# Partner rows of a rotary embedding: second projection replaced by an exchange product

### What does this kernel compute?

```python
x = x + _L0_xattn_ref(_layernorm(x, axis=-1), ctx_1024, ctx_1024, ...)

def apply_rope(x):                       # x: B, H, S, d with d = 16
    half = d // 2
    ang = pos[:, None] * freqs[None, :]
    cos, sin = (jnp.cos(ang), jnp.sin(ang))
    x1, x2 = (x[..., :half], x[..., half:])
    return jnp.concatenate([x1 * cos - x2 * sin, x1 * sin + x2 * cos], axis=-1)

q = (query @ q_w.T + q_b).reshape(B, S_q, H, d).transpose(0, 2, 1, 3)
k = (key @ k_w.T + k_b).reshape(B, S_k, H, d).transpose(0, 2, 1, 3)
v = (value @ v_w.T + v_b).reshape(B, S_k, H, d).transpose(0, 2, 1, 3)
q = apply_rope(q) * d ** (-0.5)
k = apply_rope(k)
```

### Which lines change?

The second projection is gone. TensorE makes one projection for each unit, ScalarE adds the bias and copies it to SBUF (`plain`). GpSimd multiplies `plain` by the cosines (`turned`), VectorE by the sines (`other`). TensorE then multiplies `other` by a 128x128 matrix of zeros and ones that exchanges each row with its partner row, into another bank of the ring, and VectorE adds `turned` to that bank (`whole`). The table of sines is permuted so that it can be applied ahead of the exchange. The cutting into three parts stays as it was. The exchange products of units 2 and 3 are made in the next batch's pass. Two weight matrices and two biases are no longer loaded, and the exchange matrix is. The order of the work on every engine is new.

```diff
@@ -167,15 +167,21 @@
 
 def project_context(nc, d):
 
-    JOBS = ["R0a", "R0b", "R1a", "R1b", "W0", "W1", "R2a", "R2b", "R3a", "R3b"]
-    NJOB = len(JOBS)
     RING = 6
     UNITS = 4
     BUFS = 4
-
-    def job(name, n):
-
-        return NJOB * n + JOBS.index(name)
+    JOBS = []
+    for n in range(BATCH):
+        JOBS += [("R", n, 0), ("R", n, 1)]
+        if n > 0:
+            JOBS += [("X", n - 1, 2), ("X", n - 1, 3)]
+        JOBS += [("W", n, 0), ("W", n, 1), ("X", n, 0), ("X", n, 1), ("R", n, 2), ("R", n, 3)]
+    JOBS += [("X", BATCH - 1, 2), ("X", BATCH - 1, 3)]
+    NUMBER = {what: k for k, what in enumerate(JOBS)}
+
+    def job(kind, n, u):
+
+        return NUMBER[kind, n, u]
 
     with ExitStack() as ctx:
         s = Space(nc, ctx, "ctxp")
@@ -183,11 +189,12 @@
         tbank = [s.ps(f"tbank{i}", [P, 512]) for i in range(KC)]
         ctxT = [s.sb(f"ctxT{i}", [P, KC, SQ]) for i in range(BUFS)]
         x_in = [s.sb(f"x{i}", [P, QT, D]) for i in range(BUFS)]
-        w = {k: s.sb(k, [P, KC, D]) for k in ("wk0", "wk0p", "wv0", "wq0", "wq0p")}
-        b = {k: s.sb(k, [P, KC]) for k in ("bk0", "bk0p", "bq0", "bq0p")}
+        w = {k: s.sb(k, [P, KC, D]) for k in ("wk0", "wv0", "wq0")}
+        b = {k: s.sb(k, [P, KC]) for k in ("bk0", "bq0")}
         bv0 = s.sb("bv0", [P, 2, D])
         cos, sin = s.sb("cos", [P, SQ]), s.sb("sin", [P, SQ])
         ident = s.sb("ident", [P, P])
+        partner = s.sb("partner", [P, P])
         ZROWS = 8
         zero = [s.sb(f"zero{i}", [P, ZROWS, XROW]) for i in range(2)]
         dump = s.sb("dump", [P, EXPERTS * SLOTS // P])
...
@@ -217,9 +225,10 @@
         rows_done, rows_out = s.sem("rows_done"), s.sem("rows_out")
         whole_done, high_done, rest_done, mid_done, low_done = (
             s.sems(k, UNITS) for k in ("whole_done", "high_done", "rest_done", "mid_done", "low_done"))
+        plain_done, turned_done, other_done = (s.sems(k, UNITS) for k in ("plain_done", "turned_done", "other_done"))
         parts_out = [s.sems(f"parts_out{i}", UNITS) for i in range(2)]
         v0_out = s.sems("v0_out", 2)
-        CONSTS = 5 + 4 + 2 + 2 + 1
+        CONSTS = 3 + 2 + 2 + 2 + 2
 
         block = ctx.enter_context(nc.Block())
 
...
@@ -299,11 +309,10 @@
                 pool.wait_ge(dump_set, k + 1)
                 pool.dma_start(d["xbuf"].rearrange("(p r) f -> p r f", p=P)[:, rows, :], t[:, :, :]).then_inc(xbuf_zeroed[k % 2], 16)
 
-            def add(n, u):
-                pool.wait_ge(read, job(f"R{u}b", n) + 1)
-                if n > 0:
-                    pool.wait_ge(rest_done[u], n)
-                nc.gpsimd.tensor_tensor(whole[u][:, :], turned[u][:, :], other[u][:, :], ALU.add).then_inc(whole_done[u], 1)
+            def times_cos(n, u):
+                pool.wait_ge(plain_done[u], n + 1)
+                at_least(pool, whole_done[u], n)
+                nc.gpsimd.tensor_tensor(turned[u][:, :], plain[u][:, :], cos[:, :], ALU.mult).then_inc(turned_done[u], 1)
 
             def low(n, u):
                 pool.wait_ge(mid_done[u], n + 1)
@@ -315,15 +324,17 @@
             pool.dma_start(d["ones1"].rearrange("(p f) -> p f", p=P), ones[:, :]).then_inc(ones_out, 16)
             power(1)
             ZEROS = EXPERTS * SLOTS // P // ZROWS
+            pool.wait_ge(const_in, 16 * CONSTS)
             for n in range(BATCH):
-                add(n, 0)
+                times_cos(n, 0)
+                times_cos(n, 1)
+                if n + 2 < BATCH:
+                    power(n + 2)
                 if n > 0:
                     low(n - 1, 2)
-                add(n, 1)
-                if n > 0:
                     low(n - 1, 3)
-                if n + 2 < BATCH:
-                    power(n + 2)
+                times_cos(n, 2)
+                times_cos(n, 3)
                 low(n, 0)
                 low(n, 1)
                 if n == 0:
...
@@ -341,6 +350,15 @@
 
         @block.scalar
         def _(act):
+            def read_plain(n, u):
+                bias_of, c = "bk0" if u < 2 else "bq0", u % 2
+                j = job("R", n, u)
+                act.wait_ge(full, j + 1)
+                at_least(act, turned_done[u], n)
+                at_least(act, other_done[u], n)
+                nc.scalar.activation(plain[u][:, :], bank[j % RING][:, :], ACT.Identity,
+                                     bias=b[bias_of][:, c:c + 1]).then_inc(plain_done[u], 1)
+
             def high(n, u):
                 act.wait_ge(whole_done[u], n + 1)
                 if n >= 2:
@@ -355,23 +373,29 @@
                 for c in range(KC):
                     act.wait_ge(t_full, KC * n + c + 1)
                     if n >= 2:
-                        act.wait_ge(full, job("R3b", n - 2) + 1)
+                        act.wait_ge(full, job("R", n - 2, 3) + 1)
                     nc.scalar.copy(xnT[n % 2][:, c, :], tbank[c][:, :]).then_inc(t_read, 1)
 
             read_turned(0)
+            act.wait_ge(const_in, 16 * CONSTS)
             for n in range(BATCH):
-                high(n, 0)
+                read_plain(n, 0)
+                read_plain(n, 1)
                 if n > 0:
+                    high(n - 1, 2)
+                    high(n - 1, 3)
                     mid(n - 1, 2)
-                high(n, 1)
-                if n > 0:
                     mid(n - 1, 3)
-                mid(n, 0)
                 if n + 1 < BATCH:
                     read_turned(n + 1)
+                high(n, 0)
+                high(n, 1)
+                read_plain(n, 2)
+                read_plain(n, 3)
+                mid(n, 0)
                 mid(n, 1)
-                high(n, 2)
-                high(n, 3)
+            high(BATCH - 1, 2)
+            high(BATCH - 1, 3)
             mid(BATCH - 1, 2)
             mid(BATCH - 1, 3)
 
@@ -405,24 +429,22 @@
                 nc.vector.tensor_tensor(rest[u][:, :], whole[u][:, :], parts[n % 2][u][:, 0, :],
                                         ALU.subtract).then_inc(rest_done[u], 1)
 
-            def turn(n, u):
-
-                kb, kp = ("bk0", "bk0p") if u < 2 else ("bq0", "bq0p")
-                c = u % 2
-                if n > 0:
-                    dve.wait_ge(whole_done[u], n)
-                for side, to, bias_of, table in (("a", turned, kb, cos), ("b", other, kp, sin)):
-                    j = job(f"R{u}{side}", n)
-                    dve.wait_ge(full, j + 1)
-                    nc.vector.scalar_tensor_tensor(
-                        out=to[u][:, :], in0=bank[j % RING][:, :], scalar=b[bias_of][:, c:c + 1],
-                        in1=table[:, :], op0=ALU.add, op1=ALU.mult).then_inc(read, 1)
+            def times_sin(n, u):
+
+                dve.wait_ge(plain_done[u], n + 1)
+                nc.vector.tensor_tensor(other[u][:, :], plain[u][:, :], sin[:, :], ALU.mult).then_inc(other_done[u], 1)
+
+            def add(n, u):
+                j = job("X", n, u)
+                dve.wait_ge(full, j + 1)
+                dve.wait_ge(turned_done[u], n + 1)
+                nc.vector.tensor_tensor(whole[u][:, :], bank[j % RING][:, :], turned[u][:, :], ALU.add).then_inc(whole_done[u], 1)
 
             def values(n):
                 if n >= 2:
                     dve.wait_ge(v0_out[n % 2], 16 * (n // 2))
                 for t in range(2):
-                    j = job(f"W{t}", n)
+                    j = job("W", n, t)
                     dve.wait_ge(full, j + 1)
                     nc.vector.tensor_tensor(v0[n % 2][:, 2 * t:2 * t + 2, :],
                                             bank[j % RING][:, :].rearrange("p (i f) -> p i f", i=2), bv0[:, :, :],
@@ -433,32 +455,46 @@
                 centre(n)
             dve.wait_ge(const_in, 16 * CONSTS)
             for n in range(BATCH):
-                turn(n, 0)
+                times_sin(n, 0)
+                times_sin(n, 1)
+                if n > 0:
+                    add(n - 1, 2)
+                    add(n - 1, 3)
+                if n + 2 < BATCH:
+                    measure(n + 2)
+                values(n)
                 if n > 0:
                     rest_of(n - 1, 2)
                     rest_of(n - 1, 3)
-                if n + 2 < BATCH:
-                    measure(n + 2)
-                turn(n, 1)
-                rest_of(n, 0)
-                values(n)
+                add(n, 0)
+                add(n, 1)
                 if n + 2 < BATCH:
                     centre(n + 2)
+                rest_of(n, 0)
                 rest_of(n, 1)
                 if n == 0:
                     dve.wait_ge(mask_in, 16)
                     nc.vector.tensor_scalar(bias[:, :], mask[:, :], 0.0, MASKED, ALU.is_equal, ALU.mult).then_inc(rows_done, 1)
                     nc.vector.tensor_scalar(keep[:, :], mask[:, :], 0.0, None, ALU.not_equal).then_inc(rows_done, 1)
-                turn(n, 2)
-                turn(n, 3)
+                times_sin(n, 2)
+                times_sin(n, 3)
+            add(BATCH - 1, 2)
+            add(BATCH - 1, 3)
```

(70 more changed lines are left out.)

### Where does the old version spend its time?

One profiled execution on the slowest core, in us unless ns is written; L12 is line 12 of the kernel. 1 busy time (PEld: TensorE's weight loads), 2 busy tenths in 40 slices (PEclk: granted clock), 3 DMA queues, 4 the chain that ended last, 5 costly groups with the idle time before them and its releaser, 6 DMA issues. The chain is left out here.

```text
span 5122.6 us, 93678 instructions
## 1 busy us (share of the span) xinstructions
PE 4649.7 (91%) x28272; PEld 2747.2 (54%) x28272; DVE 3684.4 (72%) x8553; ACT 2763.2 (54%) x5099; POOL 1262.1 (25%) x996
## 2 busy tenths in 40 slices
PE   8979997997689999999999999999997902999999
PEld 4536655876344444444444444444443702898898
DVE  6768876663858888888888888888884821655564
ACT  2225552222328777777777777777774100444443
POOL 5630002221711110110110111011001355454544
PEclk9989998998879999999999999999997855999999
DMA  6766654222863333244333334333313654333332
GB/s 215 228 183 188 188 154 129 77 67 90 250 134 68 59 66 76 59 79 79 57 67 70 71 63 79 77 51 70 64 36 87 193 165 149 66 63 83 63 66 35
DMA packets 326891, 520.51 MB, mean 102 GB/s; under 512 B 50000, under 2 KB 242863, under 8 KB 324192
## 3 DMA queue, kind: packets, MB, share of 16 engines
q1 hardware_dynamic: 294816, 461.48, 36.8%
q0 software_dynamic: 28208, 51.82, 4.7%
q10 hardware_dynamic: 3360, 0.98, 0.1%
HBM read 254.97 MB, written 179.55 MB: 85 GB/s over the span
## 5 line engine op out<-in xcount | busy, mean ns | idle before, releaser
L1185 DVE TENSOR_REDUCE full_peak<-full_item 128x1 f32<-128x512 f32 (+2 forms) x3392 | 2026.4, 655 | 342.7 <-PE full_item L1247 332.1
L1161 ACT ACTIVATE full_prob<-full_score 128x512 f32<-128x512 f32 (+1 forms) x3328 | 1745.3, 602 | 407.5 <-PE full_score L1257 391.4
L1247 PE MATMUL full_item<-full_kst,full_qst 49*128 49x512 f32 (+1 forms) x4096 | 1173.5, 404 | 9.5 <-DMA full_kst<-full_high 5.2
L1257 PE MATMUL full_score<-full_qst,full_kst 51*128 51x512 f32 (+1 forms) x3328 | 1030.0, 434 | 6.3 <-issue 5.5
L1247 PEld LDWEIGHTS full_item<-full_kst,full_qst 49*128 49x128 f32 x4096 | 619.9, 188 | 605.1 <-DVE full_peak L1185 540.2
L1267 PE MATMUL full_value<-full_prob,full_vaug 128*17 128x512 f32 x6656 | 881.5, 602 | 0.9 <-ACT full_raw L1149 0.5
L1257 PEld LDWEIGHTS full_score<-full_qst,full_kst 51*128 51x128 f32 (+1 forms) x3328 | 506.5, 183 | 370.1 <-ACT full_prob L1161 294.9
L1100 POOL TENSOR_TENSOR full_low<-full_low,full_keep 128x1601 f32<-128x1601 f32 x32 | 115.9, 3623 | 2014.3 <-ACT full_low L1135 2014.3
L2541 ACT ACTIVATE moe_h<-moe_hbank,moe_b 128x384 f32<-128x384 f32 (+1 forms) x320 | 199.9, 625 | 433.3 <-PE moe_hbank L2628 396.8
L2638 PE MATMUL moe_ybank<-moe_w_both,moe_h_high 128*128 128x512 f32 x1088 | 384.0, 397 | 0.0
L2575 DVE TENSOR_TENSOR moe_h_low<-moe_h,moe_h_high 128x384 fp32r<-128x384 f32 (+1 forms) x320 | 194.3, 618 | 211.3 <-ACT moe_h_high L2531 206.0
(11 more groups left out here) (270 smaller groups left out, 6706.5 us busy)
## 6 DMA issues: line engine op xcount, KB each, us to landing
full_kst<-full_high SPq DMA_DIRECT2D x256, 200.1 KB
full_ctxT<-in_ctxT SPq DMA_DIRECT2D x16, 1601.0 KB
full_kst<-full_low SPq DMA_DIRECT2D x128, 200.1 KB
win_qst<-scratch_q SPq DMA_DIRECT2D x384, 64.0 KB, 3.1
full_qst<-scratch_q SPq DMA_DIRECT2D x384, 64.0 KB
scratch_xbuf<-ctxp_zero POOLq DMA_DIRECT2D x17, 1032.0 KB, 7.7
scratch_attn<-win_raw SPq DMA_DIRECT2D x64, 256.0 KB, 2.2
scratch_q<-open_parts SPq DMA_DIRECT2D x64, 256.0 KB, 3.7
```

Source lines behind the costliest of these rows:

```text
L1161: nc.scalar.activation(prob_of(s, h, kt)[0:rows, :], score[score_bank(u)][0:rows, :], ACT.Exp, scale=SCALE).then_inc(score_read, 1)
L1185: nc.vector.tensor_reduce(peak[s.par][:, hq:hq + len(qts), c], src, AX, ALU.max).then_inc(item_read, 1)
L1247: ins = nc.tensor.matmul(ps[:, at:at + z - a], qst[s.slot][rows, h // 2, qt * P:(qt + 1) * P].bitcast(F32R), kst[s.slot][rows, h // 2, a:z ...
L1257: nc.tensor.matmul(score[score_bank(u)][0:z - a, :], kst[s.slot][rows, h // 2, a:z].bitcast(F32R), qst[s.slot][rows, h // 2, :].bitcast(F3 ...
```

### What were the times without the change?

| what | before |
|---|---|
| median of 3 runs | 5121.96 us (5121.21 to 5129.52) |
| the profiled execution | 5124.42 us, span 5122.6 us |
| span, TensorE matmul busy | 4649.7 us (91%) |
| span, VectorE busy | 3684.4 us (72%) |
| span, ScalarE busy | 2763.2 us (54%) |
| span, GpSimd busy | 1262.1 us (25%) |
| last work of the first stage | about 328 us after the start |

### What happened to the run time?

The kernel needs nearly the same time, 0.31% less.

The changed kernel takes 5109.15 us (median of 8 runs, 5099.4 to 5112.71) against 5122.88 us before (8 runs, 5115.49 to 5129.52) on the same chip: a ratio of 0.9969, 95% interval 0.9958 to 0.998, which is 10 to 22 us less. The profiled execution has a span of 5107.2 us.

The account below looks back on a forecast made before the run. TensorE was taken to bound the first stage before, VectorE after: a pass from 19.1 to 17.7 us, 16 passes by 1.4 us, 22 us less, about 2.5 given back, perhaps 1 returned; 5101 us, range 5084 to 5119.

Parts of the forecast that it names:

- first step: First stage: TensorE, busy 19.3 of 20 us, sets the pace, with a pass of about 19.1 us.
- 22 minus some 1.5 for its ends: First stage: 16 passes by 1.4 us, 22 us less; longer end chain gives back about 2.5, fewer weight loads may return 1.
- TensorE sets the pace: First stage: TensorE paces before; it loses 6.9 us and gains 3.4, then needs about 15.6 us a pass.
- VectorE takes over: First stage after the change: VectorE, no longer TensorE, sets the pace; a pass takes 17.7 us.
- 17.2 us of work a pass: VectorE, first stage: work goes from 15.1 to about 17.2 us, by 5.2 + 2.7 for 5.9 before.
- additions from PSUM at 0.68 us: VectorE: four additions a pass that read PSUM cost 0.68 us each, as the eviction of the values does.
- The sum starts from 15.1 us: VectorE, first stage: work a pass in the kernel before, taken as 15.1 us.
- sines at 1.3 us: VectorE: four multiplications a pass in SBUF, taken at 1.3 us each because cosine and sine start on the same signal.
- The 1.46 us read for a rest beside GpSimd: VectorE: a rest takes 0.68 us alone and 1.46 beside GpSimd's additions; slower by over 0.2% had chance 0.08.
- The rest was taken as unchanged: VectorE's subtraction with two SBUF operands, mean 1.06 us; no change to it entered the sum.
- 0.5 us of waits: VectorE, first stage: about 0.5 us of waits a pass on top of 17.2 us makes 17.7.
- The ends of the stage: First stage's end: longer chain of copy, exchange, addition gives back about 2.5 us; two fewer weight loads may return 1.

### Why was the prediction right in size and wrong in its first step?

**The time.** Forecast were 5101 us in 5084 to 5119, and faster; it came out at 5109.15 us. The first stage lost 24.5 us, where 22 minus some 1.5 for its ends had been reckoned. The median of the whole fell by 13.7 us (10 to 22), less than the stage. The untouched full attention scatters by 20 us between profiles (2476 to 2496 us, 2489 and 2481 in two profiles of the same changed kernel), with VectorE and ScalarE equally busy and the granted clock 0.97 or 0.98, so that single differences of some us say nothing. The 24.5 us lie outside the interval all the same, and the granted clock of a whole run was 0.938 on average in the eight runs of the changed kernel (0.936 to 0.940) against 0.940 in 26 other runs of the kernel before (0.938 to 0.943); whether a part of the missing 11 us is more than scatter is not settled. In the five other kernels that were run the whole moved with the stage to within 8 us: 36, 55, 4, 10 and 42 us in the stage, 34, 47, 10, 7 and 47 in the median.

**"TensorE sets the pace" was wrong.** This is the step that failed. The row with TensorE busy 19.26 of 20 us was taken for its proof, and VectorE's 15.61 for slack. With half of each partner projection left out of the kernel before, which takes as many products from TensorE as the change does, the pass stayed at 19.06 us. VectorE's list held it: 14.7 us of work and 4.4 us of waits inside its fixed order, 3.4 of them for a power of 128x4 elements that took GpSimd 1.04 us and stood late in its list. TensorE would have held it at 18.06 us, as the kernel before shows with the power moved forward. The trace of the kernel before had a sign of it in its waits between 30 and 300 us (us in total, times, longest):

```profile
PE ctxp_bank L479 <- DVE ctxp_turned L417: 6.7, 9, 0.8
...
DVE ctxp_other L417 <- PE ctxp_bank L479: 2.3, 3, 0.9
DVE ctxp_turned L417 <- PE ctxp_bank L479: 1.4, 2, 1.0
```

VectorE hardly waited for TensorE's banks (3.7 us in some 14 passes), and TensorE waited longer for VectorE. With the power moved forward, where TensorE does hold the pass, VectorE waited 65.4 us for the banks in the same stretch.

**The main cause.** Two limits stood one behind the other, 19.07 and 18.06 us, and the change removed both: the waits by the new order of the lists, which the prediction did not count at all, and TensorE's 18.06 by the shorter products. In the kernel before, the relief of TensorE alone gave 0.0 us a pass, moving the power forward alone 1.0, both 2.9 (second stage 42.2 us earlier, 47 us less in all). The change gives 1.9: some 4.2 us of VectorE's waits went, and some 2.3 us of busy time came onto it, so that it now has no idle time (19.86 of 20 us) and sets the pace. The changed kernel with its power in the old place was not run; that the new order took its waits away is read from its trace, where the centring waits no more in a steady pass.

**VectorE takes over.** Right: 17.2 us of work a pass were forecast and 17.1 measured, but that is luck, as the terms of the sum were off both ways. The additions from PSUM at 0.68 us were right (0.678). The sum starts from 15.1 us, where ten whole passes give 14.7. The sines at 1.3 us were near as a mean (1.18), and none takes that long: in a steady pass two take 0.68 us and two 1.60 and 1.75. The 1.46 us read for a rest beside GpSimd was such a mean too, of 2.32 and 0.68. The rest was taken as unchanged and fell from 1.06 to 0.82 us: in a steady pass all four now take 0.68, two of them while GpSimd's cosine stands, which then takes 3.54 us and not 1.25. The addition of epsilon was not counted: 0.17 us before, 2.8 us in 12 of 16 passes. Without it the pass is 0.9 us shorter and the second stage starts 11.7 us earlier. And 0.5 us of waits were added where 0.1 came.

**What was given back, and to what.** Most of the busy time that came onto VectorE (2.1 of some 2.3 us a pass) hangs on one choice: multiplying `plain` by the sines with both operands in SBUF while GpSimd multiplies from SBUF too. With the sine reading the projection's bank in PSUM instead, the sine fell from 1.18 to 0.74 us, the cosine from 1.93 to 1.53 (means), the pass from 17.2 to 15.1 us and the start of the second stage from 304.5 to 274.4 us; the kernel took 5083.61 us against 5130.57 before. The page "SBUF — State Buffer" of the Trainium skill, section "Who interferes with whom", says that a VectorE instruction with two SBUF inputs contends with a GpSimd instruction that reads SBUF. The runs agree: 1.18 with two such inputs, 0.74 with one.

**The ends of the stage.** 1.88 us in each of 16 passes would be 30.1 us, and 24.5 came, so the ends gave back 5.6 us and not 1.5. The first pass gained (14.0 us from the first statistics of the loop to the next, and 20.3 before); more than that was lost behind the last statistics (at 271.76 us before, 243.58 after), from where to the second stage it is 57.2 us before and 60.9 after, although the work of some three passes lies in it. Near the end the collisions are worse: from 270.45 us on, four sines in a row take 6.55 us, where they take 4.63 in a steady pass.

### What carries over to other kernels?

A busy share near one does not prove that an engine sets the pace: lay the work of each in-order list and its waits inside a pass side by side, and look for a limit that stands just behind the first. When such a list is rewritten, count the waits that the new order removes as carefully as the operations. Before work is moved from PSUM operands to SBUF operands on VectorE, look at what GpSimd does at that moment, down to the smallest instruction, and read the instructions one by one: a mean of 1.46 us hid one of 2.32 and one of 0.68.

### What did the runs show of the hardware?

A VectorE instruction on 128x4 elements, 0.17 us with GpSimd idle, took 2.77 us when it started 0.25 us ahead of two GpSimd multiplications from SBUF, while GpSimd was still issuing a transfer (158.94 to 159.54 us): it ended with the second multiplication, not with the first. Whether the issue of the transfer is what let GpSimd go first is not settled. The same is seen without such an issue in the kernel before, on a rest that started 0.75 us into one GpSimd addition; the next addition started while the rest was waiting, and the rest ended 0.56 us after it:

```profile
173.57 2.32 DVE L405 TENSOR_TENSOR ctxp_rest<-ctxp_whole,ctxp_parts 128x512 f32<-128x512 f32 x1 [0.97 <-ACT ctxp_parts L348]
174.05 1.28 POOL L306 TENSOR_TENSOR ctxp_whole<-ctxp_turned,ctxp_other 128x512 f32<-128x512 f32 x1
...
175.82 0.68 DVE L405 TENSOR_TENSOR ctxp_rest<-ctxp_whole,ctxp_parts 128x512 f32<-128x512 f32 x1
```

The Trainium skill, "SBUF — State Buffer", section "Who interferes with whom", says that `tensor_scalar` can enter modes that use both ports, and that of two rivals the one that issues first has the shared ports for its whole instruction while the other fully blocks. The traces agree that it blocks, and differ in how long: in both cases the waiting instruction was passed over by the next one of GpSimd as well. Taking the small addition away returned 0.9 of its 2.6 us a pass and handed the collision to the next instruction with two operands in SBUF (the rest, 0.82 to 1.09 us as a mean, the first of a pair 2.25).

It works in the other direction too. In the changed kernel a cosine that started just behind a rest ended 1.1 us after the last of four VectorE instructions in a row (two rests, two sines at 0.68 us each); the next sine ended 0.55 us after that cosine, and so on in turn:

```profile
167.81 3.54 POOL L315 TENSOR_TENSOR ctxp_turned<-ctxp_plain,ctxp_cos 128x512 f32<-128x512 f32 x1 [0.79 <-ACT ctxp_plain L359]
168.94 0.68 DVE L435 TENSOR_TENSOR ctxp_other<-ctxp_plain,ctxp_sin 128x512 f32<-128x512 f32 x1
...
170.30 1.60 DVE L435 TENSOR_TENSOR ctxp_other<-ctxp_plain,ctxp_sin 128x512 f32<-128x512 f32 x1
171.31 1.71 POOL L315 TENSOR_TENSOR ctxp_turned<-ctxp_plain,ctxp_cos 128x512 f32<-128x512 f32 x1
171.82 1.75 DVE L435 TENSOR_TENSOR ctxp_other<-ctxp_plain,ctxp_sin 128x512 f32<-128x512 f32 x1
```

The centring (`tensor_scalar`, 128x256) is blocked as well. Four took 1.37 us in the kernel of before with its power forward, where GpSimd was waiting (the first two rows), and 2.22 us in the kernel before and in the changed one. There one of the four takes 1.25 us and ends 0.15 us after GpSimd's subtraction, and the others 0.40 as ever (the last three rows, of the kernel before):

```profile
173.67 1.37 DVE L397 TENSOR_SCALAR ctxp_xn<-ctxp_x,ctxp_mv,ctxp_rstd 128x256 f32<-128x256 f32 x4
174.94 3.95 POOL L310 TENSOR_TENSOR ctxp_parts<-ctxp_rest,ctxp_parts 128x512 bf16<-128x512 f32 x3 [1.25 <-ACT ctxp_parts L352]
```

```profile
165.78 1.15 POOL L310 TENSOR_TENSOR ctxp_parts<-ctxp_rest,ctxp_parts 128x512 bf16<-128x512 f32 x1
165.83 1.25 DVE L397 TENSOR_SCALAR ctxp_xn<-ctxp_x,ctxp_mv,ctxp_rstd 128x256 f32<-128x256 f32 x1 [3.37 <-POOL ctxp_rstd L293]
...
167.00 0.40 DVE L397 TENSOR_SCALAR ctxp_xn<-ctxp_x,ctxp_mv,ctxp_rstd 128x256 f32<-128x256 f32 x1
```
